# Attention and ternary feed-forward block on eight cores: shared weight parts for the first two chunks, earlier loads for slot 0, ternary weights cast by DMA, a full-height bias product

## What was changed

The K pieces of chunks 0 and 1 are interleaved, two of the four weight parts for both chunks and then the other two, before V and Q of chunk 0 and V and Q of chunk 1; V goes by weight half first. The load queue follows this order: x_T and the tables of chunk 1 now come ahead of w_v and w_q. The loads of slot 0's first two iterations are issued after pieces 46 and 60 of the SyncE list, where they stood after piece 79 and in step 0. The ternary weights come in one casting DMA of GpSimd's queue straight into w_fT once the last Q piece has run, with no staging; VectorE subtracts 1 in place in steps 148 to 155. The bias product reads 128 rows (row 0 holds the data, the others zeros) where it read one.

```diff
@@ -37,8 +37,10 @@
 
 
 
-PIECES = []
-for _i in range(NCH):
+PIECES = ([("K", i, q, e) for q0 in (0, 2) for i in range(2) for q in (q0, q0 + 1) for e in range(2)]
+          + [(kind, i, t, h) for i in range(2)
+             for kind, t, h in [("V", t, h) for h in range(2) for t in range(4)] + [("Q", q, 0) for q in range(4)]])
+for _i in range(2, NCH):
     _k = [("K", _i, q, e) for q in range(4) for e in range(2)]
     _v = [("V", _i, t, h) for t in range(4) for h in range(2)]
     _q = [("Q", _i, q, 0) for q in range(4)]
@@ -55,6 +57,7 @@
     PIECES += _o(_g) + _ff(_g - 1) + _t(_g)
 PIECES += _ff(NT - 1)
 PIDX = {piece: p for p, piece in enumerate(PIECES)}
+LAST_PIECE = [max(p for p, piece in enumerate(PIECES) if piece[0] in "KVQ" and piece[1] == i) for i in range(NCH)]
 NITEM = {"K": 8, "V": 8, "Q": 8, "O": 8, "T": 2, "F": 9}
 ITEM = [(p, k) for p, piece in enumerate(PIECES) for k in range(NITEM[piece[0]])]
 ITEM0 = [0]
@@ -79,6 +82,7 @@
 
 ROT = [(kind, i, q) for kind, i, q, e in PIECES if (kind == "K" and e == 1) or kind == "Q"]
 ROT_N = {r: n for n, r in enumerate(ROT)}
+LAST_ROT = [max(n for n, r in enumerate(ROT) if r[1] == i) for i in range(NCH)]
 ROT_P = [PIDX[(kind, i, q, 1 if kind == "K" else 0)] for kind, i, q in ROT]
 
 
@@ -114,9 +118,9 @@
         identb = sb("identb", [128, 128], BF16)
         ones_f = sb("ones_f", [1, 128], F32)
         ones_v = sb("ones_v", [128, 64], BF16)
-        onesb = sb("onesb", [1, 128], BF16)
+        onesb = sb("onesb", [128, 128], BF16)
         bias_row = sb("bias_row", [1, D], F32)
-        biasb = sb("biasb", [1, D], BF16)
+        biasb = sb("biasb", [128, D], BF16)
         sc_sb = sb("sc_sb", [1, 4], F32)
         sprime_bc = sb("sprime_bc", [128, 1], F32)
         rs_bc = sb("rs_bc", [128, 1], F32)
@@ -130,7 +134,6 @@
         exp_b = [sb(f"exp_b{i}", [128, 1024], BF16) for i in range(4)]
         recb = sb("recb", [128, 512], F32)
         avc = sb("avc", [128, 512], F32)
-        w_sti = [sb(f"w_sti{i}", [128, 1024], I32) for i in range(2)]
 
         pSC = [ps(f"pSC{i}", [128, 1024], F32) for i in range(2)]
         pAV = ps("pAV", [128, 512], F32)
@@ -160,7 +163,7 @@
         s_ident, s_brow, s_asc, s_maskb = sem("s_ident"), sem("s_brow"), sem("s_asc"), sem("s_maskb")
         s_cons, s_bcmm, s_bc = sem("s_cons"), sem("s_bcmm"), sem("s_bc")
         s_wk, s_wq, s_wv = sems("s_wk", 4), sems("s_wq", 4), sems("s_wv", 2)
-        s_oT, s_wsti, s_wfT = sem("s_oT"), sems("s_wsti", 2), sem("s_wfT")
+        s_oT, s_wf, s_wfT = sem("s_oT"), sem("s_wf"), sem("s_wfT")
         s_xT, s_cs = sems("s_xT", 2), sems("s_cs", 2)
         s_pc, s_evA, s_evD = sem("s_pc"), sem("s_evA"), sem("s_evD")
         s_rc, s_rs, s_re, s_krot = sem("s_rc"), sem("s_rs"), sem("s_re"), sem("s_krot")
@@ -198,37 +201,42 @@
         def pool_prog(g):
             def xload(i):
                 if i >= 2:
-                    g.wait_ge(s_pc, 20 * (i - 1))
+                    g.wait_ge(s_pc, LAST_PIECE[i - 2] + 1)
                 g.dma_start(out=x_T[i % 2][:].rearrange("p (a c) -> p a c", a=8),
                             in_=x_kvT[i]).then_inc(s_xT[i % 2], 16)
 
             def csload(i):
                 c = slice(i * 512, (i + 1) * 512)
                 if i >= 2:
-                    g.wait_ge(s_rc, 8 * (i - 1))
-                    g.wait_ge(s_rs, 8 * (i - 1))
+                    g.wait_ge(s_rc, LAST_ROT[i - 2] + 1)
+                    g.wait_ge(s_rs, LAST_ROT[i - 2] + 1)
                 g.dma_start(out=cs_b[i % 2][:, 0:512], in_=cosb[:, c]).then_inc(s_cs[i % 2], 16)
                 g.dma_start(out=cs_b[i % 2][:, 512:1024], in_=sinb[:, c]).then_inc(s_cs[i % 2], 16)
 
-            g.dma_start(out=w_k[0][:].rearrange("p (a c) -> p a c", a=8), in_=wkT[0]).then_inc(s_wk[0], 16)
+            def wkload(q):
+                g.dma_start(out=w_k[q][:].rearrange("p (a c) -> p a c", a=8), in_=wkT[q]).then_inc(s_wk[q], 16)
+
+            wkload(0)
             xload(0)
+            wkload(1)
+            xload(1)
+            wkload(2)
             csload(0)
-            for q in range(1, 4):
-                g.dma_start(out=w_k[q][:].rearrange("p (a c) -> p a c", a=8),
-                            in_=wkT[q]).then_inc(s_wk[q], 16)
+            wkload(3)
+            csload(1)
             for h in range(2):
                 g.dma_start(out=w_v[h][:].rearrange("p (a c) -> p a c", a=8),
                             in_=wvT[h]).then_inc(s_wv[h], 16)
             for q in range(4):
                 g.dma_start(out=w_q[q][:].rearrange("p (a c) -> p a c", a=8),
                             in_=wqT[q]).then_inc(s_wq[q], 16)
-            xload(1)
-            csload(1)
             g.dma_start(out=maskb[:], in_=masks).then_inc(s_maskb, 16)
             g.dma_start(out=identb[:], in_=identm).then_inc(s_ident, 16)
             for i in range(2, NCH):
                 xload(i)
                 csload(i)
+            g.wait_ge(s_pc, PIDX[("Q", NCH - 1, 3, 0)] + 1)
+            g.dma_start(out=w_fT[:].rearrange("p (a c) -> p a c", a=8), in_=ternT).then_inc(s_wf, 16)
             g.wait_ge(s_pc, PIDX[("K", NCH - 1, 3, 1)] + 1)
             g.dma_start(out=w_oT[:].rearrange("p (a c) -> p a c", a=8), in_=woT).then_inc(s_oT, 16)
 
@@ -279,11 +287,6 @@
                 sy.dma_start(out=v_run[bi][:, 0:n * 128].rearrange("p (a c) -> p a c", a=n),
                              in_=v_scr[j, :, 0:n, :]).then_inc(s_vr[bi], 16)
 
-            def wload(ic):
-                if ic >= 2:
-                    sy.wait_ge(s_wfT, ic - 1)
-                sy.dma_start(out=w_sti[ic % 2][:], in_=ternT[:, ic, :]).then_inc(s_wsti[ic % 2], 16)
-
             def xo_load(g):
                 if g >= 4:
                     sy.wait_ge(s_out[g % 4], 16 * (g // 4))
@@ -310,7 +313,8 @@
             sy.dma_start(out=sc_sb[0:1, 0:1], in_=ascale).then_inc(s_asc, 16)
             for p in range(UPFRONT):
                 store_of(p)
-            kv_load(0)
+                if p in (46, 60):
+                    kv_load((46, 60).index(p))
             for s in range(NSTEP):
                 for p in (DONE[s - 1] if s else []):
                     if p < 160:
@@ -320,10 +324,8 @@
                                 xo_load(g)
                     else:
                         out_moves(p)
-                if first_unit(s) and UN[2 * s][0] + 1 < len(ITERS):
+                if first_unit(s) and 1 < UN[2 * s][0] + 1 < len(ITERS):
                     kv_load(UN[2 * s][0] + 1)
-                if 138 <= s < 154 and s % 2 == 0:
-                    wload((s - 138) // 2)
             for p in DONE[NSTEP - 1]:
                 out_moves(p)
             for p in range(NOVER, len(PIECES)):
@@ -347,7 +349,7 @@
                     wait_taken(te, p - 2)
                 if kind in "KVQ":
                     te.wait_ge(s_xT[i % 2], 16 * (i // 2 + 1))
-                    if i == 0:
+                    if i < 2:
                         te.wait_ge({"K": s_wk, "Q": s_wq}[kind][q] if kind != "V" else s_wv[e], 16)
                 elif kind == "O":
                     te.wait_ge(s_an, 8 * (i // 4 + 1))
@@ -395,7 +397,7 @@
                                    w_fT[:, k * 1024 + q * 512:k * 1024 + (q + 1) * 512],
                                    start=(k == 0), stop=False, skip_group_check=True)
                 else:
-                    mm = te.matmul(bank[:, :], onesb[0:1, :], biasb[0:1, q * 512:(q + 1) * 512],
+                    mm = te.matmul(bank[:, :], onesb[:, :], biasb[:, q * 512:(q + 1) * 512],
                                    start=False, stop=True, skip_group_check=True)
                 if k == NITEM[kind] - 1:
                     mm.then_inc(s_pc, 1)
@@ -445,7 +447,7 @@
 
             for m in range(ITEM0[UPFRONT]):
                 item(m)
-            te.wait_ge(s_cons, 6)
+            te.wait_ge(s_cons, 8)
             for s in range(NSTEP):
                 scores(2 * s)
                 scores(2 * s + 1)
@@ -534,12 +536,14 @@
             v.tensor_scalar(sc_sb[0:1, 1:2], sc_sb[0:1, 0:1], 1e-5, None, op0=ALU.max).then_inc(s_cons, 1)
             v.wait_ge(s_cons, 2)
             v.reciprocal(sc_sb[0:1, 2:3], sc_sb[0:1, 1:2]).then_inc(s_cons, 1)
-            v.memset(onesb[:], 1.0).then_inc(s_cons, 1)
             v.memset(ones_v[:], 1.0).then_inc(s_cons, 1)
+            v.memset(onesb[:], 0.0).then_inc(s_cons, 1)
+            v.memset(biasb[:], 0.0).then_inc(s_cons, 1)
             v.memset(epsb[:], EPS)
-            v.wait_ge(s_cons, 3)
+            v.wait_ge(s_cons, 6)
+            v.memset(onesb[0:1, :], 1.0).then_inc(s_cons, 1)
             v.wait_ge(s_brow, 16)
-            v.tensor_scalar(biasb[:], bias_row[:], sc_sb[0:1, 2:3], None, op0=ALU.mult).then_inc(s_cons, 1)
+            v.tensor_scalar(biasb[0:1, :], bias_row[:], sc_sb[0:1, 2:3], None, op0=ALU.mult).then_inc(s_cons, 1)
             v.wait_ge(s_bcmm, 2)
             v.tensor_copy(sprime_bc[:], pFl[0][:, 0:1]).then_inc(s_bc, 1)
```

(12 more changed lines are left out.)

## The program it belongs to

```python
def _L0_attn_ref(x, W_qkv, W_o):
    qkv = jnp.einsum('bsi,oi->bso', x, W_qkv)
    Q, K, V = jnp.split(qkv, 3, axis=-1)
    Q, K, V = (to_heads(Q), to_heads(K), to_heads(V))
    Q, K = (apply_rope(Q), apply_rope(K))
    scores = jnp.einsum('bhqd,bhkd->bhqk', Q, K) / jnp.sqrt(jnp.float32(d_k))
    causal = jnp.tril(jnp.ones((S, S), dtype=bool))
    attn = jax.nn.softmax(jnp.where(causal, scores, -jnp.inf), axis=-1)
    out = jnp.einsum('bhqk,bhkd->bhqd', attn, V)
    out = out.transpose(0, 2, 1, 3).reshape(B, S, d_model)
    return jnp.einsum('bsi,oi->bso', out, W_o)

def _L0_ffn_ref(x, ternary_weight, bias, act_scale):
    scale = jnp.maximum(act_scale, 1e-05)
    x_int = jnp.clip(jnp.round(x / scale), -QB, QB)
    x_dq = jnp.nan_to_num(x_int * scale, nan=0.0, posinf=10000.0, neginf=-10000.0)
    w = ternary_weight.astype(jnp.float32) - 1.0
    return jnp.einsum('bsi,oi->bso', x_dq, w) + bias

x = _layernorm(x + _L0_attn_ref(x, W_qkv, W_o), axis=-1)
x = _layernorm(x + _L0_ffn_ref(x, ternary_weight, bias, act_scale), axis=-1)
```

## Baseline

| | before |
|---|---|
| median of 3 runs (lowest to highest) | 1007.59 us (1004.12 to 1032.6) |
| profiled execution: time, span of the slowest core | 1006.42 us, 1004.9 us |
| spans of the 8 cores | 988.5 to 1004.9 us |
| TensorE busy (PE) | 875.3 us, 87% |
| ScalarE busy (ACT) | 614.5 us, 61% |
| VectorE busy (DVE) | 413.0 us, 41% |
| chain that ended last, PE share | 73% |
| same, DMA share | 9%, of which w_v<-wvT 4%, q_run<-q_scr 2%, w_sti<-ternT 2% |

### One profiled run, no edit

The page is one execution under the profiler, slowest core; times in us unless marked ns, Lnnn a source line. Parts: engine busy times, 40 slices in busy tenths (PEclk is TensorE's granted clock), DMA queues, the critical chain, the costliest instruction groups (busy, mean ns, idle before and its releaser), DMA issues.

```text
span 1004.9 us, 18880 instructions; the slowest of 8 cores (988.5 to 1004.9 us)
## 1 busy us (share of the span) xinstructions
PE 875.3 (87%) x5958; PEld 365.1 (36%) x6052; DVE 413.0 (41%) x861; ACT 614.5 (61%) x789; POOL 20.0 (2%) x41
## 2 busy tenths in 40 slices
PE   2699998387999999999999599699999999999574
PEld 1255455133443344334533233233333333333221
DVE  1214424174354434322444234344443553453665
ACT  0133333275777777777777378588878888887110
POOL 3000000000000000000000000000000000000000
PEclk9799999698999999999999799799999999999887
DMA  9995553643464235423333747313423404311211
GB/s 121 170 176 130 120 116 100 122 101 89 113 135 138 80 122 115 122 79 116 92 95 87 190 143 215 90 42 112 133 62 113 131 26 122 117 43 42 84 57 48
DMA packets 53810, 108.30 MB, mean 108 GB/s; under 512 B 7123, under 2 KB 37971, under 8 KB 50260
## 3 DMA queue, kind: packets, MB, share of 16 engines
q1 hardware_dynamic: 48388, 88.11, 30.1%
q0 software_dynamic: 5328, 18.98, 12.4%
HBM read 96.67 MB, written 29.36 MB: 125 GB/s over the span
## 4 chain that ended last, share of the span: by engine, by line
PE 73%; DMA 9%; issue 5%; DVE 5%; ACT 5%; SPq 2%; POOL 0%; DVEq 0%; ACTq 0%; another core or an unknown queue 0%; POOLq 0%
PE pSC L413 14%; PE pAV L436 13%; PE pFl L373 10%; PE pSM L441 10%; PE pFl L369 8%; PE pFl L381 6%; PE pFl L394 6%; PE pFl L385 5%; DMA w_v<-wvT 4%; ACT exp_b L512 4%; DMA q_run<-q_scr 2%; DMA w_sti<-ternT 2%; PE pFl L398 1%; SPq L273 1%; DMA q_scr<-krot 1%
## 5 line engine op out<-in xcount | busy, mean ns | idle before, releaser
L512 ACT ACTIVATE exp_b<-pSC 128x1024 bf16<-128x1024 f32 (+2 forms) x576 | 516.6, 949 | 193.9 <-PE pSC L413 193.6
L436 PE MATMUL pAV<-exp_b,v_run 128*64 128x512 bf16 (+7 forms) x1280 | 222.4, 356 | 26.0 <-DVE exp_b L666 12.2
L441 PE MATMUL pSM<-exp_b,ones_v 128*64 128x512 bf16 (+7 forms) x1280 | 213.6, 346 | 0.0
L413 PE MATMUL pSC<-q_run,k_run 64*128 64x512 bf16 (+7 forms) x1280 | 180.5, 347 | 34.7 <-DMA q_run<-q_scr 26.5
L369 PE MATMUL pFl<-x_T,w_k 128*128 128x512 bf16 x483 | 120.1, 387 | 18.4 <-DMA x_T<-x_kvT 12.3
L373 PE MATMUL pFl<-w_v,x_T 128*128 128x512 bf16 x488 | 123.4, 393 | 10.7 <-DMA w_v<-wvT 7.5
L436 PEld LDWEIGHTS pAV<-exp_b,v_run 128*64 128x64 bf16 x1280 | 74.0, 109 | 129.1 <-issue 100.8
L413 PEld LDWEIGHTS pSC<-q_run,k_run 64*128 64x128 bf16 x1280 | 57.2, 94 | 171.4 <-issue 166.5
L394 PE MATMUL pFl<-w_fT,xqT 128*128 128x512 bf16 x235 | 70.5, 411 | 15.1 <-DVE xqT L601 6.8
L441 PEld LDWEIGHTS pSM<-exp_b,ones_v 128*64 128x64 bf16 x1280 | 73.0, 111 | 24.4 <-issue 0.9
L369 PEld LDWEIGHTS pFl<-x_T,w_k 128*128 128x128 bf16 x512 | 45.3, 99 | 83.1 <-issue 39.5
(11 more groups left out here) (52 smaller groups left out, 429.5 us busy)
## 6 DMA issues: line engine op xcount, KB each, us to landing
x_T<-x_kvT POOLq DMA_DIRECT2D x8, 1024.0 KB, 11.0
k_scr<-krot SPq DMA_DIRECT2D x32, 256.0 KB, 2.3
v_scr<-v_stg SPq DMA_DIRECT2D x8, 1024.0 KB, 5.2
y<-x_own SPq DMA_DIRECT2D x16, 512.0 KB, 4.8
k_run<-k_scr SPq DMA_DIRECT2D x32, 256.0 KB, 4.1
v_run<-v_scr SPq DMA_DIRECT2D x8, 1024.0 KB, 6.9
out<-y SPq DMA_DIRECT2D x16, 512.0 KB, 2.9
k_run<-k_scr SPq DMA_DIRECT2D x32, 192.0 KB, 3.3
```

What stands on the lines that cost most here:

```text
L413: mm = te.matmul(pSC[u % 2][:, e * 512 + off:e * 512 + off + nc_], k_run[bi][r, t * 128:(t + 1) * 128], q_run[bi][r, c0:512], start=True, ...
L436: te.matmul(pAV[hh * 64:(hh + 1) * 64, c0:512], v_run[bi][:, t * 128 + hh * 64:t * 128 + (hh + 1) * 64], exp_b[u % 4][:, hh * 512 + off:hh ...
L441: mm = te.matmul(pSM[hh * 64:(hh + 1) * 64, c0:512], ones_v[:], exp_b[u % 4][:, hh * 512 + off:hh * 512 + off + nc_], tile_position=(0, hh ...
L512: sc.activation(exp_b[u % 4][:].rearrange("p (e c) -> p e c", e=2)[:, :, 0:w], pSC[u % 2][:].rearrange("p (e c) -> p e c", e=2)[:, :, 0:w] ...
```

## Expected

TensorE was taken to bound the kernel, idle on transfers in three places; 8 us (start), 18 (slot 0), 16 plus 1 or 2 (ternary weights) and 0 (bias) summed to 43 us, so 964 us, range 948 to 983.

## On the chip

Faster: a run takes 3.1% less time than it did.

| | before | after |
|---|---|---|
| median, us | 1005.86 | 974.02 (973.57 to 974.39) |
| ratio to before, 95% interval | 1 | 0.9686 [0.9662, 0.9711] |
| profiled execution: time, span of the slowest core | 1006.42, 1004.9 | 974.39, 972.9 |
| spans of the 8 cores | 988.5 to 1004.9 | 962.6 to 972.9 |
| TensorE busy | 875.3 us, 87% | 882.0 us, 91% |

By the medians of the table the change took 31.8 us off (3.1% by the ratio), where 43 were forecast. The strip of 40 slices (24.3 us each), TensorE and its granted clock, shows which holes are gone.

A forecast was written before the change was run, and what follows sets the result against it.

The forecast's parts named there:

- The start: Up-front projections of chunks 0 and 1: K of two chunks fills the wait, chunk 1 ends near 95 us instead of 103; 8 us saved.
- Its rate: Load queue at the start: an estimated 8.1 us per MB, putting the end of w_v near 57 us and w_q near 73 us.
- Slot 0's loads: First scores after the projections wait 19.3 us for q_run; issued two to three dozen us earlier, the load is hidden: 18 us saved.
- The later waits for the query loads: The other four waits for q_run, 7 us together, left as they are.
- strongest counter-case: Slot 0 bound by its load chain and SyncE's issue: 26 us return as q_run waits, 2 MB transfer delays attention's loads; 1003 us.
- The ternary weights: Step 140, where the chain stands 15.8 us on w_sti while VectorE holds up masks and takes: 16 us saved.
- the sunk clock: At the ternary weights' wait: 1 or 2 us more saved where the clock had sunk in the gap.
- The bias product: The product over 128 rows streams as many columns as before: 0 us.

## Looking back

### Why the prediction was right in the whole and wrong in its parts

The kernel went from 1005.9 to 974.0 us, a ratio of 0.9686 [0.9662, 0.9711]. The forecast was 964 us, 948 to 983, faster by over 2%. The main cause of the gain is two transfer waits of TensorE that were moved off its path: the wait for the first query and key loads of slot 0 and the wait for the ternary weights. Alone in the old kernel, the earlier slot loads took it to 988.5 us (ratio 0.9849) and the casting DMA for the ternary weights to 992.0 us (0.9894). A third part, which was forecast at nothing, is the bias product over 128 rows: with one row again the new kernel took 979.9 us (0.9761), of which about 2 us are shown to be its doing. The reordered start, forecast at 8 us, was worth nothing that could be measured (0.9704 with the old start put back). The four ratios add up to 3.5%, against 3.1% measured; each is uncertain by 0.2 to 0.5%.

**The start: 8 us forecast, about 0 measured. This is the step that failed.** The prediction timed the load queue and let the K products of two chunks run as soon as weights and x_T were there. Its rate held: it put the end of w_v at 57 us and of w_q at 73 us, and they landed at 57.9 and about 70 us. What it left out is what takes the K products away: they are rotated with tables that now come at 34.9 us where rotation began at 22.8 us before, and are stored from two buffers by transfers that run beside the casting loads. The first store went out at 37.2 us and took 21.4 us; the rotation stood, its input buffers stayed full, and TensorE stopped for 12.7 us on the slowest core (6.6 to 12.7 us over the eight), its granted clock at 1.2 GHz for 6.8 to 13.7 us there. In the old kernel the first stores were nearly as slow (up to 18.9 us), but there only the K products of one chunk came ahead of V: their four pairs fit the four input buffers of the rotation, and TensorE waited for w_v then, so it cost little. Two experiments show this chain. With four buffers for rotated K in place of two the kernel took 964.3 us, and with the tables moved ahead in the queue, two buffers kept, 966.4 us. The size was even set too low: with four buffers the first scores start 10.8 us earlier in the median core, and the clock does not fall there.

The Trainium skill says in "DMA: Bandwidth & Descriptors", section "Queues, rings and completion order", that each DMA engine goes round-robin, packet by packet, between the queues it has work for. The trace agrees so far as it goes: the stores of K (256 KB each) finished in 2.1 us at best and took up to 25.0 us while the casting queue was full; the arbitration itself is not visible in it.

**Slot 0's loads: 18 us forecast, 15 measured.** The mechanism was right: with the first two loads issued among the up-front projections, the scores follow the last projection at once. The size came from the slowest core's row, 19.3 us. On the eight cores of the same execution this wait was 13.9 to 19.3 us, with a median of 16.3; the slowest core was slowest partly because its wait was the longest. The later waits for the query loads, which the prediction had left as they were, took 5.8 to 9.7 us per core before and 5.9 to 10.4 us after. Its strongest counter-case, that the time would come back as such waits, did not happen.

**The ternary weights: 16 us and 1 or 2 more forecast, 11 measured.** The mechanism was right, the term was read from the wrong row. The chain of waits gave 15.8 us for the transfer, but that was how long the transfer took, not how long TensorE stood. VectorE waited 12.4 us for it, and TensorE, which had work queued, waited 9.8 us on the slowest core for the masks that VectorE held up, and 6.3 to 10.7 us over the eight. With the casting DMA alone the stage from the first scores to the first output product became 12.3 us shorter in the median core, more than the idle time. The forecast's 1 or 2 us for the sunk clock point to the difference: in the old kernel the granted clock was at 1.2 GHz for 6.8 to 13.7 us around the end of this wait on every core, and with the casting DMA it did not fall there. The new load, of 2 MB, took 15.8 us as well, with over 40 us to spare.

**The bias product: 0 forecast, about 2 us shown.** That it "streams as many columns as before" is true, and the products took the same time each (384 and 379 ns). But between full products a product over one row starts 0.1 us later and holds off the next by 0.1 us. With 32 of them that is at most 6 us. The measured times differ by 5.9 us (979.9 and 974.0), but this agreement is in part chance. In the stage with two thirds of these products, cores with one row took 320.6 us in the median and cores with 128 rows 318.5, at the same granted clock, and the stage behind it was no shorter with 128. The rest of the 5.9 us is not shown to be the bias product's: with one row five of the eight cores, against three, had a further stretch at 1.2 GHz in that stage, which goes with about 2.5 us.

The Trainium skill's "TensorEngine Tiling (Array Packing)", section "Tiling Modes", says that changing the tiling mode drains TensorE. The distances fit that (0.32 us from start to start around a product over one row and 0.31 us from a full product to scores over 64 rows, 0.22 us between full ones); whether it is a drain or another delay at the same place, and whether one row counts as another mode, no run here tells.

By the stages of the median core, the time to the first scores fell by 18.0 us where 26 were forecast (start and slot 0), the stage with the ternary weights by 12.5 us where 17 or 18 were, and the rest by 1.5 us where nothing was. The forecast was 10 us too low, mostly for the start, and the range held because it reached 19 us further up, not because each term was right. That it came out faster by over 2% rests on the two waits, which alone add up to 2.6%.

### What to carry to other kernels

When work is pulled forward into a loading phase, follow what it produces to the end, with the new landing times: tables, rotation, stores, and the buffers between them, and not only the operands that it reads. Take the worth of a wait from what the bounding engine stood idle, in the median core, with the stretch of lower clock behind it, and not from the duration of the transfer or from the slowest core's row. For a small product between full ones, measure from start to start: its own duration can look the same while its neighbours are held off. Then read its worth from its stage, on cores with the same clock, before the total time is put down to it.

### What the runs showed of the hardware that was not expected

- A 256 KB store that takes 2.1 us at best took up to 25.0 us while the casting load queue of the same core was full.
- A matmul over one row among matmuls over 128 rows costs 0.1 us before and 0.1 us behind it, although the profile gives it the same duration (384 against 379 ns). The same 0.1 us stands between matmuls over 128 rows and over 64 (0.31 us from start to start, against 0.22).
- A wait of TensorE can cost more than its length: in the old kernel 6.3 to 10.7 us of idle time came with 6.8 to 13.7 us of granted clock at 1.2 GHz, and without both the stage was 12.3 us shorter in the median core.
- The eight cores, with the same work, differed by 5.4 us in one wait for loads (13.9 to 19.3 us), and by 6.1 us in the new stop at the start (6.6 to 12.7 us).
